# Transposes before the weight product, seven stages for the expert weights, and layer-norm roots as a GpSimd power

### What does this kernel compute?

```python
def _layernorm(x, axis=-1, eps=1e-05):
    m = jnp.mean(x, axis=axis, keepdims=True)
    v = jnp.var(x, axis=axis, keepdims=True)
    return (x - m) / jnp.sqrt(v + eps)

# attention; h is the layer norm of its input, times ln_g, plus ln_b
query, keys, values = lin(h, Wq, bq), lin(h, Wk, bk), lin(h, Wv, bv)
qw = jnp.exp(lin(query, Wqa, bqa) * scale)
qw = qw / jnp.cumsum(qw, axis=1)
pooled_query = jnp.cumsum(qw * query, axis=1)
mixed_keys = pooled_query * keys
kw = jnp.exp(lin(mixed_keys, Wka, bka) * scale)
kw = kw / jnp.cumsum(kw, axis=1)
pooled_keys = jnp.cumsum(kw * mixed_keys, axis=1)
return pooled_keys * values

# experts
logits = xt @ Wr.T + bias          # softmax, top 2, weights normed
y = jnp.einsum('tei,eih->teh', jax.nn.silu(g) * u, Wd)
return routed + silu(xt @ sWg) * (xt @ sWu) @ sWd

# the block
x = x + _layernorm(attn(_layernorm(x)))
x = x + _layernorm(ffn(_layernorm(x)))
```

### What was edited?

- The loads of Wq, Wqa and the small constants are issued by ScalarE's queue, Wq first, instead of behind the first input on SyncE's.
- TensorE does 13 warming products, then the transposes of batch 0, then `fold`; the three warming products behind `fold` are gone. ScalarE applies `affine(0)` before it copies the folded weight. VectorE applies the refine of batch 1 before it waits for `fold`.
- The two blocks `w_stage` of 768 columns become three stages of 512, and `rows` gives four, so there are seven stages. `w_down` is loaded behind all staged weights, and the last attention weights behind the third instead of the fourth.
- Each root is one GpSimd `pow` of the variance with -0.5, on up to 4 columns. The refining steps and ScalarE's Ln and Exp are gone. The roots stand in GpSimd's program order: the third and fourth ahead of its additions of `x1`, the fifth between its two halves, the seventh ahead of the gathers of the last tile, the eighth and ninth behind all gathers and ahead of GpSimd's last additions.

```diff
--- before.py
+++ after.py
@@ -47,7 +47,7 @@
     RING = 4
     U = B * C
     SCALE = 1.0 / float(D) ** 0.5
-    WARM_START, WARM_FIRST, WARM_ROUTER, WARM_UP, WARM_TOKENS, WARM_GATHER, WARM_GATHERED = 7, 3, 7, 9, 11, 4, 5
+    WARM_START, WARM_ROUTER, WARM_UP, WARM_TOKENS, WARM_GATHER, WARM_GATHERED = 13, 7, 9, 11, 4, 5
 
     GROUP = (NJ - 2) // 2
     OUT_GROUPS = [slice(0, GROUP), slice(GROUP, NJ - 2), slice(NJ - 2, NJ)]
@@ -84,11 +84,13 @@
 
         w_stage = sb("w_stage", [P, 2, EW])
 
-        row_halves = rows[:].rearrange("p (b j) d -> p b (j d)", b=B)
         wq_rows = p_feat[:, 0, 0:C * D].rearrange("p (c d) -> p c d", c=C)
         w_fold = m_feat[:, :, S:S + D]
-        stages = [w_stage[:, 0], w_stage[:, 1], row_halves[:, 0], row_halves[:, 1]]
-        stages = [stage[:, 0:C * GU] for stage in stages]
+        own_stages = w_stage[:].rearrange("p s n -> p (s n)").rearrange("p (s n) -> p s n", n=C * GU)
+        row_stages = rows[:].rearrange("p j d -> p (j d)").rearrange("p (s n) -> p s n", n=C * GU)
+        N_OWN = own_stages.shape[1]
+        STAGES = N_OWN + 2 * B
+        stages = [own_stages[:, n] for n in range(N_OWN)] + [row_stages[:, n] for n in range(2 * B)]
         w_hi = sb("w_hi", [P, NX, C * GU], F32R)
         w_lo = sb("w_lo", [P, NX, C * GU], F32R)
         w_down = sb("w_down", [P, NX, D])
@@ -120,6 +122,7 @@
         tok_lo = idx_f[:, N_IDX - 1:]
         stats = sb("stats", [P, NJ, 6])
         mv = sb("mv", [P, 4, NJ, 2])
+        minus_half = sb("minus_half", [P, NJ])
         ln_t = sb("ln_t", [P, 4, 7, NJ])
         router = p_feat[:].rearrange("p c t -> p (c t)")
         rt = router[:, 0:12 * NJ * E].rearrange("p (n j e) -> p n j e", j=NJ, e=E)
@@ -154,7 +157,7 @@
         col_in, wfold_in, wq_in, wrest_in = sem("col_in"), sem("wfold_in"), sem("wq_in"), sem("wrest_in")
         fold_psum, fold_ready, w_ready = sem("fold_psum"), sem("fold_ready"), sem("w_ready")
         down_in = sem("down_in")
-        stage_in = [sem(f"stage_in{i}") for i in range(4)]
+        stage_in = [sem(f"stage_in{i}") for i in range(STAGES)]
         consts, consts2 = sem("consts"), sem("consts2")
         v_chain = sem("v_chain")
         var_ready, root_ln, root_ready = (sem(n) for n in ("var_ready", "root_ln", "root_ready"))
@@ -190,7 +193,7 @@
 
 
         DVE, POOL = "dve", "pool"
-        plan = [(n, POOL) for n in (0, 1, 2, 0, 1, 2, 3, 0, 1, 2, 3, 0, 1, 2, 3, 0, 1)]
+        plan = [(n % STAGES, POOL) for n in range(NX)]
         N_DVE = sum(who == DVE for _, who in plan)
 
         def expert_at(n):
@@ -268,23 +271,19 @@
 
             load_x(0)
             load_x(1)
-            sp.dma_start(col[:], misc).then_inc(col_in, 16)
-            sp.dma_start(wq_rows, attn_w[:, 0]).then_inc(wfold_in, 16)
-            sp.dma_start(w_attn[:, 0], attn_w[:, 1]).then_inc(wfold_in, 16)
             for h in range(2, 2 * B):
                 load_x(h)
             sp.dma_start(w_attn[:, 1:3], attn_w[:, 2:4]).then_inc(wq_in, 16)
 
             for n in range(NX):
                 stage = plan[n][0]
-                if stage >= 2 and fills(n) == 1:
-                    sp.wait_ge(hT_psum, (stage - 1) * C)
+                if stage >= N_OWN and fills(n) == 1:
+                    sp.wait_ge(hT_psum, ((stage - N_OWN) // 2 + 1) * C)
                 wait_stage_free(sp, n)
                 sp.dma_start(stages[stage], expert_w[:, expert_at(n), 0:C * GU]).then_inc(stage_in[stage], 16)
-                if n == 5:
-                    sp.dma_start(w_down[:], expert_w[:, :, C * GU:]).then_inc(down_in, 16)
-                if n == 3:
+                if n == 2:
                     sp.dma_start(w_attn[:, 3:5], attn_w[:, 4:6]).then_inc(wrest_in, 16)
+            sp.dma_start(w_down[:], expert_w[:, :, C * GU:]).then_inc(down_in, 16)
             for b in range(B):
                 sp.wait_ge(xn_ready, (b + 1) * JB // 2)
                 sp.wait_ge(xn_dve, (b + 1) * JB // 2)
@@ -369,11 +368,10 @@
 
             pe.wait_ge(consts2, 2)
             keep_warm(WARM_START)
+            transposed(0, 0)
             pe.wait_ge(wfold_in, 32)
             pe.wait_ge(col_in, 16)
             fold()
-            transposed(0, 0)
-            keep_warm(WARM_FIRST)
             pe.wait_ge(fold_ready, 1)
             project_as_ready(w_fold, h_feat, hT_ready, 1, 0, qa_psum)
             transposed(2, 1)
@@ -561,15 +559,10 @@
 
         @block.scalar
         def _(act):
+            act.dma_start(wq_rows, attn_w[:, 0]).then_inc(wfold_in, 16)
+            act.dma_start(w_attn[:, 0], attn_w[:, 1]).then_inc(wfold_in, 16)
+            act.dma_start(col[:], misc).then_inc(col_in, 16)
             act.preload_act_table_set("natural_log_exp_and_others")
-
-            def roots(n):
-
-                act.wait_ge(var_ready, n)
-                i, a = norm_order[n - 1]
-                act.activation(ln_t[:, i, 1, a], ln_t[:, i, 0, a], ACT.Ln).then_inc(root_ln, 1)
-                act.wait_ge(root_ln, n)
-                act.activation(ln_t[:, i, 2, a], ln_t[:, i, 1, a], ACT.Exp, scale=-0.5).then_inc(root_ready, 1)
 
             def attention_norm(n, b, in_batch=range(JB)):
 
@@ -663,36 +656,28 @@
                 act.activation(y_tiles[:, u].rearrange("p t d -> p (t d)"), bank[1][:], ACT.Copy).then_inc(y_done[1], 1)
 
             act.wait_ge(col_in, 16)
-            roots(1)
+            affine(0)
             fold()
-            affine(0)
-            roots(2)
-            split_hi(0, 2)
+            split_hi(0, 1)
             act.wait_ge(bias_ready, 3)
             exps(0, 0, qa_psum)
             affine(1)
             inverse(0, 0)
-            split_hi(2, 5)
+            split_hi(1, 5)
             exps(0, 1, qa_psum)
-            split_hi(5, 6)
             inverse(0, 1)
-            split_hi(6, 9)
+            split_hi(5, 9)
             exps(1, 0, ka_psum)
             inverse(1, 0)
             split_hi(9, 12)
             exps(1, 1, ka_psum)
-            split_hi(12, 13)
             inverse(1, 1)
-            split_hi(13, NX)
-            roots(3)
-            act.wait_ge(w_lo_pool, 1 + max(n for n in range(NX) if plan[n][0] >= 2))
+            split_hi(12, NX)
+            act.wait_ge(w_lo_pool, 1 + max(n for n in range(NX) if plan[n][0] >= N_OWN))
             attention_norm(3, 0, range(0, JB // 2))
-            roots(4)
             attention_norm(3, 0, range(JB // 2, JB))
             attention_norm(4, 1)
-            roots(5)
             normalise(5)
-            roots(6)
             hi(0)
             hi(1)
             normalise(6)
@@ -731,7 +716,6 @@
             for o in range(len(OUT_GROUPS)):
 
                 i, a = norm_order[6 + o]
-                roots(7 + o)
                 act.wait_ge(shift_ready, 5 + o)
                 for j in range(a.start, min(a.stop, NJ - 1)):
                     act.activation(total[:, j], total[:, j], ACT.Identity, bias=ln_t[:, i, 6, j:j + 1],
@@ -769,9 +753,6 @@
 
                 i, a = norm_order[n - 1]
                 v.wait_ge(root_ready, n)
-                chain(v.tensor_tensor(ln_t[:, i, 3, a], ln_t[:, i, 2, a], ln_t[:, i, 2, a], ALU.mult))
-                chain(v.scalar_tensor_tensor(ln_t[:, i, 4, a], ln_t[:, i, 3, a], -0.5, ln_t[:, i, 0, a], ALU.mult, ALU.mult))
-                chain(v.scalar_tensor_tensor(ln_t[:, i, 5, a], ln_t[:, i, 4, a], 1.5, ln_t[:, i, 2, a], ALU.add, ALU.mult))
                 if want_shift:
                     v.scalar_tensor_tensor(ln_t[:, i, 6, a], mv[:, i, a, 0], -1.0, ln_t[:, i, 5, a], ALU.mult, ALU.mult).then_inc(shift_ready, 1)
 
@@ -790,9 +771,10 @@
                     chain(v.tensor_scalar(bias_s[:, 0], bqa, SCALE, None, ALU.mult))
                     v.tensor_scalar(bias_s[:, 1], bka, SCALE, None, ALU.mult).then_inc(bias_ready, 1)
                     v.tensor_copy(r_hi[:], wr).then_inc(r_split, 1)
+                refine(b + 1)
+                if b:
                     v.wait_ge(fold_psum, 2)
                     v.scalar_tensor_tensor(bias_s[:, 0], bank[5][:, 0:C], SCALE, bias_s[:, 0], ALU.mult, ALU.add).then_inc(bias_ready, 2)
-                refine(b + 1)
                 normalise(b + 1, x_tok, rows, hat_ready)
 
             v.wait_ge(r_split, 1)
@@ -1063,6 +1045,17 @@
 
             pool_experts = taken_by(POOL)
 
+            def roots(n):
+
+                i, a = norm_order[n - 1]
+                g.wait_ge(var_ready, n)
+                g.tensor_tensor(ln_t[:, i, 5, a], ln_t[:, i, 0, a], minus_half[:, a], ALU.pow).then_inc(root_ready, 1)
+
+            g.memset(minus_half[:], -0.5).then_inc(consts2, 1)
+            g.wait_ge(consts2, 5)
+            roots(1)
+            roots(2)
+
             def split_lo(first, last):
                 for i, n in list(enumerate(pool_experts))[first:last]:
                     e = expert_at(n)
@@ -1086,9 +1079,9 @@
                     g.tensor_tensor(m_feat[:, c, a], e_feat[:, c, a], m_feat[:, c, a], ALU.mult).then_inc(eq_ready, 1)
 
             g.wait_ge(hat_ready, NJ)
```

(13 more changed lines are left out.)

### Where does the old version spend its time?

The page is one execution under the profiler, slowest core; times in us unless marked ns, Lnnn a source line. Parts: engine busy times, 40 slices in busy tenths (PEclk is TensorE's granted clock), DMA queues, the critical chain, the costliest instruction groups (busy, mean ns, idle before and its releaser), DMA issues.

```text
span 179.4 us, 2479 instructions
## 1 busy us (share of the span) xinstructions
PE 126.1 (70%) x673; PEld 87.0 (48%) x674; DVE 107.6 (60%) x280; ACT 78.5 (44%) x161; POOL 88.2 (49%) x100
## 2 busy tenths in 40 slices
PE   5399999975995059979998999999999940000000
PEld 1284544422443025476666899999899920000000
DVE  1744497649879899379853444543454412459673
ACT  2017936268571567551133355545564570003041
POOL 5001691869896380000177777777700004777750
PEclk9969999997899657999999999999999995555555
DMA  5932619934620002400024446667997352335413
GB/s 155 311 124 58 222 39 339 355 108 142 164 70 0 2 0 91 143 4 0 2 68 104 108 106 185 199 164 131 135 126 207 128 170 84 104 101 161 132 45 132
DMA packets 15243, 22.05 MB, mean 123 GB/s; under 512 B 1664, under 2 KB 11008, under 8 KB 15232
## 3 DMA queue, kind: packets, MB, share of 16 engines
q1 hardware_dynamic: 12928, 15.62, 27.2%
q0 software_dynamic: 2304, 6.29, 16.9%
HBM read 15.62 MB, written 6.29 MB: 122 GB/s over the span
## 4 chain that ended last, share of the span: by engine, by line
PE 40%; DVE 18%; POOL 13%; DMA 12%; issue 7%; ACT 5%; SPq 3%; DVEq 0%; POOLq 0%
PE bank L438 12%; PE bank L459 8%; PE bank L425 5%; DMA w_stage<-expert_w 5%; POOL h_feat L1125 4%; POOL m_feat L1125 4%; PE bank L347 3%; DMA w_attn<-attn_w 3%; POOL s_feat L1116 3%; PE bank L337 2%; DVE w_stage L977 2%; PE bank L355 2%; PE bank L328 2%; DMA s_feat<-normed,token_of 2%; PE bank L448 2%
## 5 line engine op out<-in xcount | busy, mean ns | idle before, releaser
L1116 POOL DMA_INDIRECT s_feat<-normed,token_of x32 | 30.6, 955 | 13.3 <-issue 8.8
L870 DVE TENSOR_TENSOR xl<-bank,xh 128x512 fp32r<-128x512 f32 x20 | 13.6, 690 | 23.1 <-ACT xh L635 23.1
L438 PE MATMUL bank<-w_hi,xh 128*128 (+1 forms) x78 | 21.8, 302 | 0.3 <-DVE w_attn L877 0.3
L328 PE MATMUL bank<-h_feat,w_attn 128*128 128x512 f32 x48 | 21.3, 592 | 0.0
L459 PE MATMUL bank<-w_down,act_rows 128*128 (+1 forms) x78 | 20.5, 386 | 0.5 <-ACT act_rows L650 0.5
L368 PE MATMUL bank<-ones_bf 128*128 128x512 bf16 x46 | 14.3, 463 | 8.6 <-DVE x_tok L858 6.5
L438 PE MATMUL bank<-w_lo,xh 128*128 (+1 forms) x78 | 20.2, 281 | 0.0
L1070 POOL TENSOR_TENSOR w_lo<-w_stage,w_hi 128x512 fp32r<-128x512 f32 x10 | 12.6, 1274 | 13.8 <-DVE rows L781 13.8
L1125 POOL DMA_INDIRECT h_feat<-y_slots,slot_of x8 | 8.1, 1008 | 22.4 <-DMA y_slots<-p_feat 20.3
L438 PE MATMUL bank<-w_hi,xl 128*128 (+1 forms) x78 | 15.7, 282 | 0.0
L438 PEld LDWEIGHTS bank<-w_hi,xh 128*128 128x128 f32 x78 | 14.7, 189 | 0.4 <-issue 0.4
(11 more groups left out here) (144 smaller groups left out, 258.8 us busy)
## 6 DMA issues: line engine op xcount, KB each, us to landing
y_slots<-p_feat SPq DMA_DIRECT2D x16, 256.0 KB, 2.8
w_stage<-expert_w SPq DMA_DIRECT2D x10, 256.0 KB, 3.3
w_down<-expert_w SPq DMA_DIRECT2D x1, 2176.0 KB, 10.4
rows<-expert_w SPq DMA_DIRECT2D x7, 256.0 KB, 2.8
x_tok<-x SPq DMA_DIRECT2D x4, 256.0 KB, 4.1
w_attn<-attn_w SPq DMA_DIRECT2D x2, 512.0 KB, 5.1
normed<-rows SPq DMA_DIRECT2D x2, 512.0 KB, 2.9
out<-e_feat SPq DMA_DIRECT2D x2, 384.0 KB, 2.7
```

The lines of the kernel that those rows point to most:

```text
L328: last = pe.matmul(att_bank(pair, oc)[:], w[:, ic, oc * P:(oc + 1) * P], src[:, ic, b * S:(b + 1) * S], start=ic == 0, stop=ic == C - 1)
L438: last = pe.matmul(dst, a[:, u, t, c, :], w[:, bass.ds(experts[t], 1), c * GU:(c + 1) * GU], start=n == 0, stop=n == len(parts) - 1)
L870: v.tensor_tensor(xl[:, u].rearrange("p t c s -> p (t c s)"), bank[2 + par][:], xh[:, u].rearrange("p t c s -> p (t c s)").bitcast(F32), A ...
L1116: g.indirect_dma_start(out=x_tiles[:, p % RING, t], out_offset=None, in_=normed, in_offset=bass.IndirectOffsetOnAxis(token_of[:, m:m + 1], ...
```

### How fast was the old version?

| | before |
|---|---|
| time, median of 3 runs | 182.44 us (181.67 to 183.42) |
| profiled execution | 181.14 us, span 179.4 us |
| TensorE busy | 126.1 us (70%) |
| VectorE busy | 107.6 us (60%) |
| ScalarE busy | 78.5 us (44%) |
| GpSimd busy | 88.2 us (49%) |
| chain that ended last | PE 40%, DVE 18%, POOL 13%, DMA 12%, issue 7%, ACT 5% |

### Faster or slower?

The kernel now needs 2.7% more time.

The changed kernel takes 187.33 us (median of 10 runs, 185.38 to 188.66), against 182.32 us before: a ratio of 1.0271, 95% interval 1.0223 to 1.0319. It is slower by 2.7%. Each ratio is taken over executions in the faster of the kernel's two states alone, so it need not equal the quotient of the medians. The profiled execution has a span of 184.9 us against 179.4.

The account below looks back on a forecast made before the run. The prediction let the last wait decide in each of four changed stretches. From 182.44 us it took 1.4 (start), 2.1 and 1.4 (stages), and added 0.7 (second norms) and 1.2 (end): 179.4 us, range 176.2 to 183.2.

Parts of the forecast that it names:

- The end: Last norm: one root ahead of the last two gathers, GpSimd's additions ending near 177.5 us behind VectorE's 176.82; +1.2 us.
- The stretch to the router: Second norms: a power saves about 0.5 us per path, but GpSimd's second-half additions wait for the root; +0.7 us net.
- The stages: Middle of attention: ScalarE's staged-weight stall goes, `mix_keys` gains 2.1 us; TensorE's eight products get back 1.4 us.
- The start: Kernel start: loads first on ScalarE's queue, transposes fill TensorE's wait, scores near 12.7 instead of 14.13 us; -1.4 us.
- The rival that was named: Powers of 1.5 us or more, in series at five roots, add 5 us: about 184.5 us; slower by over 1% 0.14.

### Why was the prediction wrong?

The forecast was 179.4 us (176.2 to 183.2), faster. The measured time is 187.33 us, a ratio of 1.027, slower.

**Main cause.** The roots were moved into the program of GpSimd, whose queue and whose waiting partner, VectorE, both work in order. With all nine roots put back on ScalarE, and everything else of the change kept, the kernel took 0.978 (0.968 to 0.988) of the time before, against 1.027 with the powers: 4.9% of 182.3 us, about 9 us, are lost by the move of the roots, in the traces 5.2 us at the end and 3.6 us between attention and router. The largest single piece is a wait of 7.55 us of VectorE for one root; moving that root ahead brought 3.2 us. With the seven stages and the later load of `w_down` alone, on the kernel before, the ratio was 0.978 too. The change thus joined a gain of 2.2% with a larger loss.

**The end, forecast at +1.2 us, was +5.16: the step that failed.** The forecast counted the seventh root as one instruction of 0.5 us ahead of the last two gathers, and 0.7 us for GpSimd's last additions ending behind VectorE's. It looked only at what the root delays on GpSimd, and not at who waits for it. VectorE's program asks for that root at once after the third tile's statistics, and does all later sums behind it. So VectorE stood still for 7.55 us (160.94 to 168.49) while gathered rows lay ready, and was then late with everything: the last variance came 27.25 us after the first gather, against 23.96 before. With that root moved ahead of the gathers of token tile 5 instead of 7, and no other edit, the wait was 2.57 us and the stretch 24.05 us. That is 3.2 of the 5.16 us. The other 1.87 lie behind the last variance, 7.3 us to the end instead of 5.43. There GpSimd's additions do follow the last root, as forecast, but they did not end last: they ended at 180.64 us, VectorE's at 181.26. They cost by other ways. VectorE's own last steps run beside them and got slower: shift, normalising and additions took 0.67, 0.89 and 1.27 us where they took 0.16, 0.41 and 0.76 before. With the last three roots on ScalarE they took 0.16, 0.41 and 0.76 again. So it is 3.66 us from the last variance to VectorE's last addition, instead of 2.85. From there to the end of the span it is 3.64 instead of 2.58: the last two outputs were issued at 180.67 and 181.28 us, before at 173.80 and 176.84, and the last one took 2.7 us to land instead of 2.2. What the rest of this 1.06 us is stays open.

**The stretch to the router, forecast at +0.7 us, was +3.55.** The mechanism was named rightly: GpSimd's additions of the second half of the tokens wait for the fifth root. They started at 64.03, 11.7 us behind the attention values, against 8.58 us before. Two things were mis-sized. First, the forecast priced a power at 0.5 us and set against the wait a saving of about 0.5 us per root, which doesn't exist: one power of four columns takes 1.03 us (0.98 for three, 0.69 for two), and from variance to shift the new path takes 1.28 us and the old 1.32. Secondly, the forecast had no term for TensorE's clock. From the values to the sixth variance it is 15.38 us instead of 13.06 (13.05 with all roots back on ScalarE), from there to the router 9.54 instead of 8.31. The second part lies with TensorE's clock: its granted share was 0.50 up to 70 us, over two microseconds behind the sixth variance (67.71), where before it was 0.50 up to 68 us, ahead of that variance (68.76); the transposes and the seven warming products behind them took 2.38 and 2.52 us instead of 1.50 and 1.67. Four more warming products, on the kernel with the last three roots put back on ScalarE, brought the part from 9.65 to 8.38 us (three traces without them: 9.54 to 9.94); the time as a whole fell by 0.2%, which is not resolved. That is one trace against three, and the clock's rise moved between executions of the same instructions, so this share is likely and not proven. Moving the fifth root behind all additions recovered 1.1 us of the first part in the trace, and VectorE then waited 1.70 us for that root.

**The stages, forecast at -3.5 us (2.1 + 1.4), gave -4.26.** This was right in mechanism. The wait of 4.00 us of ScalarE for a staged weight went, TensorE's eight products fell from 5.40 to 3.70 us at full clock, and the product itself started 2.89 us earlier counted from the scores. The seven stages with the later load of `w_down`, on the kernel before, showed 37.29 us from scores to values, as the whole change did (37.31). Which of the two took the wait away is not shown, since both were always changed together.

**The start, forecast at -1.4 us, was +0.89.** The forecast let the first transposes fill TensorE's wait for a weight, with their rows "ready near 8.3 us"; that is the step that failed. The forecast took the landing times of the input from the old order of loads. In the new order, with the weights' loads beside them from a second queue, the input came 1.73 us later to VectorE (5.44 against 3.71), and its second part later still (6.89), so the rows were ready at 10.87. From there to the scores it took 4.15 us, close to the 4.4 of the forecast. That the power is not the cause is shown by the kernel without powers: 5.32 us for the input, 10.63 for the rows. From 4 to 8 us the transfers ran at 376 to 380 GB/s after the change, at 269 to 299 before. No run moves the weights' loads alone, so that they delayed the input is read from the traces and not shown by an experiment. The Trainium skill says as much on its page "DMA: Bandwidth & Descriptors", section "Issuing engines are not separate DMA queues": all queues feed the same 16 DMA engines, and a second issuing engine saves only the time of issuing. This case's traces agree: the first weight's issue moved from 2.31 to 0.79 us, but the other weight of the product, which TensorE had waited for, landed only about 1 us earlier (issue plus landing: 1.26 + 5.6 against 2.78 + 5.1 us), and the input, which everything now waits for, 1.73 us later. In the whole the new start was neutral: with and without it, all roots on ScalarE and seven stages in both, the kernel took 177.66 and 177.60 us.

**The rival that was named** (a power of 1.5 us or more, in series) gave 184.5 us, the right direction for a wrong reason: the powers cost about 1.0 us or less. A large part of the time went to where they stand: moving one of them by two tiles gave back 3.2 us.

### What carries over to other kernels?

Before moving a small instruction to another engine, write down two orders: what stands ahead of it on its new engine, and what stands behind its result in the program of each engine that waits for it. The cost can be the wait between the two, 7.55 us here, and not the instruction, 0.90 us. When a stage's pace is changed, the loads' landing times and the warming of TensorE belong to the new pace and have to be read anew. A change of several parts is best timed part by part: here one part was worth -2.2% and was hidden behind another worth about +4.9%.

### What did the runs show of the hardware?

- GpSimd's power is slow per element: 1.03 us in the mean for 128x4 values, where its addition of 128x256 takes 0.72 us. With fewer columns it was cheaper: 0.69 us for two (one instruction), 0.90 and 1.05 for three.
- VectorE slows down beside GpSimd's additions. The same shift of 128x2 values took 0.67 us beside them and 0.16 without, the normalising of one tile 0.89 and 0.41. The shift of 128x4 at 62.96 us of the kernel before shows it too, 0.65 us during an addition. The Trainium skill's page "SBUF — State Buffer", section "Who interferes with whom", has it that VectorE and GpSimd share a port pair under an exclusive lock, and that a VectorE instruction with two inputs in SBUF contends with a GpSimd instruction that reads SBUF; for the shift, which has two, the trace agrees: it ends at 179.25, when the first of GpSimd's additions (from 178.52, 0.73 us each) is done.
- TensorE's granted clock can rise and be lost again within one gap: after warming it was 0.99 in the window 66 to 68 us, and with 2.03 us idle ahead of the transposes it was 0.50 in the next, in the kernel with the last three roots on ScalarE. The moment also moved between executions of the same instructions: from 66 to 68 us it was 0.50 in the changed kernel and 0.97 in the one with only the seventh root moved, which differ only far behind that point, and the nine warming products ahead had taken 4.00 us in both.
